# A graph network's adjacency build: scale tables moved ahead of the chunk rows, degree counts and flag moved behind later batches

## What was changed

Four moves in the build's head. VectorE computes the scale tables (L1058 to L1076) ahead of the five chunk rows (L1048 to L1055) instead of behind them. The thresholds for the degrees (`degree_steps`) go from behind batch 0 to behind batch 1 and into columns of `adj` that no early batch writes; their counts on TensorE go from ahead of batch 0 to behind batch 1, and into PSUM bank 7, which nothing else uses at that time. `degrees` goes from behind batch 1 to behind batch 3, the reciprocal of the roots and the flag from behind batches 3 and 2 to behind batch 6; TensorE waits for the flag ahead of its first early sum instead of the first entry transpose. ScalarE takes one square root of a constant ahead of its first slot edges, and the roots of the degrees behind its fifth batch instead of its third.

```diff
-        steps16 = place((WIN + 1) * (WINDOWS + 1) // 2, tall).bitcast(F16)[:, 0:(WIN + 1) * WINDOWS].rearrange(
-            "p (d q) -> p d q", d=WIN + 1)
+        steps16 = [adj[:, 20 + 2 * (d // 3), WINDOWS * (2 + d % 3):WINDOWS * (3 + d % 3)] for d in range(WIN + 1)]
...
-            pe.wait_ge(s_steps, 1)
-            for g in range(WCOLS):
-                for d in range(WIN + 1):
-                    mm = nc.tensor.matmul(ps[0:WQ, 6, g * (WIN + 1) + d:g * (WIN + 1) + d + 1],
-                                          steps16[:, d, g * WQ:(g + 1) * WQ], ones16[:, 0:1], start=True, stop=True)
-            mm.then_inc(s_counted, 1)
+            def degree_counts():
+                pe.wait_ge(s_steps, 1)
+                for g in range(WCOLS):
+                    for d in range(WIN + 1):
+                        mm = nc.tensor.matmul(ps[0:WQ, 7, g * (WIN + 1) + d:g * (WIN + 1) + d + 1],
+                                              steps16[d][:, g * WQ:(g + 1) * WQ], ones16[:, 0:1], start=True, stop=True)
+                mm.then_inc(s_counted, 1)
...
                 pe.wait_ge(s_y, g + 1)
-                if g == 0:
-                    pe.wait_ge(s_flag, 1)
-                else:
+                if g >= 1:
                     pe.wait_ge(s_upd, g)
...
                 multiply(b % 2, b // 2)
                 if b == 1:
+                    degree_counts()
+                if b == 4:
                     degree_total()
...
                     place = b - EARLY_FROM
+                    if place == 0:
+                        pe.wait_ge(s_flag, 1)
...
+            act.wait_ge(s_ident, 2)
+            nc.scalar.activation(root[:, 0:1], ones_col, ACT.Sqrt)
             slot_edges(0)
...
                 evict(b % 2, b // 2)
-                if b == 2:
+                if b == 4:
                     act.wait_ge(s_deg1, 1)
                     nc.scalar.activation(root[0:WQ, :], root[0:WQ, :], ACT.Sqrt).then_inc(s_sqrt, 1)
...
-            for g in range(WCOLS):
-                dve.wait_ge(s_chunk, g + 1)
-                link(V.tensor_scalar(junk[:, g, :], ps[0:WQ, g, 0:CHUNK], wfirst[:, g:g + 1], 0.0, ALU.is_lt, ALU.add,
-                                     accum_out=found[:, g:g + 1]))
...
             dve.wait_ge(s_decay, 16)
             link(V.tensor_scalar(keep, decay, 0.0, -DT, ALU.max, ALU.mult))
...
             V.tensor_scalar(unscale, pow2, 2.0**-SPLIT_TOP * DT, None, ALU.mult).then_inc(s_tab, 1)
 
+            for g in range(WCOLS):
+                dve.wait_ge(s_chunk, g + 1)
+                link(V.tensor_scalar(junk[:, g, :], ps[0:WQ, g, 0:CHUNK], wfirst[:, g:g + 1], 0.0, ALU.is_lt, ALU.add,
+                                     accum_out=found[:, g:g + 1]))
...
                 batch(b % 2, b // 2)
                 if b == 0:
                     norm_factors()
+                if b == 1:
                     degree_steps()
-                if b == 1:
+                if b == 3:
                     degrees()
-                if b == 3:
+                if b == 6:
                     dve.wait_ge(s_sqrt, 1)
                     V.reciprocal(dinv[0:WQ, :], root[0:WQ, :]).then_inc(s_norms, 1)
-                if b == 2:
                     dve.wait_ge(s_degsum, 1)
-                    link(V.tensor_copy(total[0:1, :], ps[0:1, 6, 64:65]))
+                    link(V.tensor_copy(total[0:1, :], ps[0:1, 7, 64:65]))
                     V.tensor_scalar(flag[0:1, 0:1], total[0:1, :], float(EDGES), None, ALU.not_equal).then_inc(s_flag, 1)
```

More of the change, by code:

```diff
@@ L566, in _ @@
                 nc.tensor.transpose(ps[:, g, 0:WQ], wedge[:, g, :], ident[0:WQ, 0:WQ]).then_inc(s_keysT, 1)
-            pe.wait_ge(s_steps, 1)
-            for g in range(WCOLS):
-                for d in range(WIN + 1):
-                    mm = nc.tensor.matmul(ps[0:WQ, 6, g * (WIN + 1) + d:g * (WIN + 1) + d + 1],
-                                          steps16[:, d, g * WQ:(g + 1) * WQ], ones16[:, 0:1], start=True, stop=True)
-            mm.then_inc(s_counted, 1)
+            def degree_counts():
[5 more added lines that the diff above has]
+                mm.then_inc(s_counted, 1)
             def degree_total():
                 pe.wait_ge(s_deg, 1)
-                nc.tensor.matmul(ps[0:1, 6, 64:65], deg_sum[0:WQ, :], ones_col[0:WQ, :], start=True, stop=True
+                nc.tensor.matmul(ps[0:1, 7, 64:65], deg_sum[0:WQ, :], ones_col[0:WQ, :], start=True, stop=True
                                  ).then_inc(s_degsum, 1)
@@ L1076, in _ @@
             V.tensor_scalar(unscale, pow2, 2.0**-SPLIT_TOP * DT, None, ALU.mult).then_inc(s_tab, 1)
+            for g in range(WCOLS):
+                dve.wait_ge(s_chunk, g + 1)
+                link(V.tensor_scalar(junk[:, g, :], ps[0:WQ, g, 0:CHUNK], wfirst[:, g:g + 1], 0.0, ALU.is_lt, ALU.add,
+                                     accum_out=found[:, g:g + 1]))
+                link(V.tensor_scalar(start_f[:, g:g + 1], found[:, g:g + 1], ps[0:WQ, g, CHUNK + 1:CHUNK + 2], 0.0,
+                                     ALU.add, ALU.max))
+                V.tensor_scalar(start_i[:, g:g + 1], start_f[:, g:g + 1], float(EDGES - SLOTS), None, ALU.min
+                                ).then_inc(s_start, 1)
             mv = mean_var[:, :].rearrange("p (k s) -> p k s", s=2)
@@ L1115, in degree_steps @@
                 for d in range(WIN + 1):
-                    last_ = V.tensor_scalar(steps16[:, d, :], key_r, float(LANES * d + 1), None, ALU.is_ge)
+                    last_ = V.tensor_scalar(steps16[d], key_r, float(LANES * d + 1), None, ALU.is_ge)
                 last_.then_inc(s_steps, 1)
@@ L1120, in degrees @@
                 dve.wait_ge(s_counted, 1)
-                sums = ps[0:WQ, 6, 0:WCOLS * (WIN + 1)].rearrange("p (g d) -> p g d", d=WIN + 1)
+                sums = ps[0:WQ, 7, 0:WCOLS * (WIN + 1)].rearrange("p (g d) -> p g d", d=WIN + 1)
                 link(V.tensor_copy(root[0:WQ, :].rearrange("p (g d) -> p g d", d=WIN), sums[:, :, 1:WIN + 1]))
```

## What the kernel has to compute

```python
h = jnp.maximum(_layernorm(x), 0.0)
h = jnp.tanh(h @ W_in + b_in)
deg = jnp.clip(segment_sum(ones, dst), 1.0, None)[:, None]
decay = relu(clearance)
for _ in range(12):
    agg = segment_sum(h[src], dst) / deg
    diff = jnp.tanh(gelu(agg @ W1 + b1) @ W2 + b2)
    h = h + (diff - decay * h) * 0.5
x = x + h
h = jnp.maximum(_layernorm(x), 0.0)
h = relu(gcn_conv(h, src, dst, G1, gb1))      # dinv[src] * dinv[dst] weights, dinv = rsqrt(deg + 1)
x = x + gcn_conv(h, src, dst, G2, gb2)
```

## The kernel as it stood

| | |
|---|---|
| median of 3 runs | 1304.34 us (1304.32 to 1305.17) |
| the profiled execution's own time | 1304.02 us |
| its span in the trace | 1302.3 us |
| busy: TensorE / VectorE / ScalarE / GpSimd | 1255.2 / 401.7 / 299.5 / 43.4 us |
| chain that ended last | PE 88%, DVE 8%, issue 2% |
| in that chain, one-hots of the build (DVE L1162) | 5% |

### Its profile

The page is one execution under the profiler, slowest core; times in us unless marked ns, Lnnn a source line. Parts: engine busy times, 40 slices in busy tenths (PEclk is TensorE's granted clock), DMA queues, the critical chain, the costliest instruction groups (busy, mean ns, idle before and its releaser), DMA issues.

```text
span 1302.3 us, 17275 instructions
## 1 busy us (share of the span) xinstructions
PE 1255.2 (96%) x7194; PEld 707.7 (54%) x7194; DVE 401.7 (31%) x817; ACT 299.5 (23%) x438; POOL 43.4 (3%) x56
## 2 busy tenths in 40 slices
PE   2798999999999999999999999999999999999998
PEld 1666465564564555645655556456564564565545
DVE  7899123131130131311302213113022132382312
ACT  1798222131121121311212213112122131120100
POOL 4800000000000000000000000000000000000000
PEclk7899999999999999999999999999999999999999
DMA  4000100000000000000000000000000000220101
GB/s 99 3 1 1 63 1 1 1 1 0 0 0 0 0 0 0 0 0 0 0 0 0 0 0 0 0 0 0 0 0 0 0 1 17 72 60 1 50 17 34
DMA packets 24553, 13.77 MB, mean 11 GB/s; under 512 B 6174, under 2 KB 23610, under 8 KB 24389
## 3 DMA queue, kind: packets, MB, share of 16 engines
q1 hardware_dynamic: 22334, 11.88, 3.5%
q10 hardware_dynamic: 1782, 1.06, 0.4%
q0 software_dynamic: 400, 0.33, 0.1%
HBM read 9.42 MB, written 3.44 MB: 10 GB/s over the span
## 4 chain that ended last, share of the span: by engine, by line
PE 88%; DVE 8%; issue 2%; ACT 0%; DMA 0%; DVEq 0%; SPq 0%; POOL 0%; ACTq 0%; POOLq 0%
PE ps L711 63%; PE ps L753 10%; PE ps L744 9%; DVE scratch L1162 5%; PE ps L628 3%; PE ps L825 1%; DVE lo L1145 1%; PE ps L561 0%; PE ps L611 0%; PE ps L570 0%; DVE cols L1361 0%; DMA adj<-in_dst_dram 0%; DVE state L1388 0%; PE ps L566 0%; DVE ps L1289 0%
## 5 line engine op out<-in xcount | busy, mean ns | idle before, releaser
L711 PE MATMUL ps<-adj,hi 128*128 128x512 f16 (+2 forms) x2275 | 747.2, 352 | 1.3 <-DVE lo L1145 1.3
L711 PE MATMUL ps<-adj,lo 128*128 128x512 f16 (+2 forms) x2184 | 730.3, 351 | 0.0
L711 PEld LDWEIGHTS ps<-adj,hi 128*128 128x128 f16 x2275 | 220.8, 97 | 228.0 <-issue 14.5
L711 PEld LDWEIGHTS ps<-adj,lo 128*128 128x128 f16 x2184 | 212.4, 97 | 224.1 <-issue 18.2
L1289 DVE TENSOR_TENSOR ps<-ps,bias 128x512 f32<-128x512 f32 (+1 forms) x84 | 53.9, 641 | 532.5 <-PE ps L753 532.5
L949 ACT ACTIVATE scratch<-ps 128x512 f32<-128x512 f32 (+1 forms) x84 | 46.3, 551 | 614.7 <-DVE ps L1289 614.5
L940 ACT ACTIVATE scratch<-ps,b1c,cols 128x512 f32<-128x512 f32 (+2 forms) x168 | 112.0, 724 | 170.7 <-PE ps L744 169.9
L753 PEld LDWEIGHTS ps<-w,scratch 128*128 128x128 f32 x1200 | 144.2, 192 | 8.1
L753 PE MATMUL ps<-w,scratch 128*128 128x128 f32 x1200 | 146.1, 275 | 0.0
L744 PE MATMUL ps<-scratch,w 128*128 128x512 f32 (+2 forms) x336 | 137.8, 538 | 0.0
L1282 DVE TENSOR_TENSOR scratch<-ps,scratch 128x512 f32<-128x512 f32 (+2 forms) x84 | 51.9, 619 | 178.5 <-PE ps L744 131.3
(11 more groups left out here) (143 smaller groups left out, 268.9 us busy)
## 6 DMA issues: line engine op xcount, KB each, us to landing
scratch<-rdeg_scratch SPq DMA_DIRECT2D x1, 1562.5 KB, 9.0
state<-in_x_dram SPq DMA_DIRECT2D x5, 256.0 KB, 3.8
scratch<-in_x_dram SPq DMA_DIRECT2D x5, 256.0 KB, 2.8
x_scratch<-state SPq DMA_DIRECT2D x5, 256.0 KB, 2.8
scratch<-dinv_scratch SPq DMA_DIRECT2D x5, 256.0 KB, 3.8
state<-x_scratch SPq DMA_DIRECT2D x5, 256.0 KB, 2.8
out_dram<-state SPq DMA_DIRECT2D x5, 256.0 KB
adj<-adj ACTq DMA_DIRECT2D x1, 390.6 KB, 9.2
```

The costliest lines, as they stand in the source:

```text
L711: return nc.tensor.matmul(bank, values[:, k, :], adj[:, k, c0:c0 + n], start=is_first, stop=is_last)
```

## On the chip

About level: a run takes 0.27% less time than it did.

| | before | after |
|---|---|---|
| median of 11 runs | 1304.91 us (1303.04 to 1305.90) | 1301.11 us (1300.27 to 1303.13) |
| ratio after/before, 95% interval | | 0.9973 (0.9965 to 0.9981) |
| span of the profiled execution | 1302.3 us | 1298.5 us |

The kernel is faster by 0.27% (0.19 to 0.35%), 3.8 us between the medians and 3.8 us between the spans.

The account below looks back on a forecast made before the run. The prediction took VectorE to bound the kernel where the change acts; 2.0 us from tables plus 2.35 us from degrees, 4.35 us off 1304.34 us, gave about 1300.0 us, range 1298.4 to 1302.2.

Parts of the forecast that it names:

- VectorE bounds the head: Build: VectorE has no idle time after the early batches (9.80 of 9.80 us busy), so earlier head work reaches the kernel's end.
- Tables ahead of the chunk rows: Head: 2.07 us of tables nearly fit VectorE's 1.88 us idle ahead of the chunk rows; counted as 2.0 us gained.
- The proviso: Condition on the tables' 2.0 us: gathered edges land in time for keys asked for 2 us earlier.
- Degrees: Early batches: waits of 1.64 us for counts and 1.41 us for roots go, 0.7 us new waiting; net 2.35 us.
- Sum: Whole kernel: 2.0 us from tables plus 2.35 us from degrees, 4.35 us off 1304.34 us.
- The strongest way to no gain: Behind the head: clock rises four batches later, TensorE bounds those, some 4 us given back, 1304 us; within 0.2% had 0.14.

## Review

### Why the forecast of the time held while its two terms did not

The main cause of the gain: in the kernel before VectorE, which sets the pace of the build, stood idle in its first four batches for 1.64 us (degree counts), 0.41 us (a product of TensorE behind those counts) and 1.41 us (square roots of the degrees), 3.46 us in all; with the counts, the degrees and the roots asked for some batches later, all that is left is one wait of 0.49 us. With the moves of the degrees alone the kernel took 1302.11 us against 1304.91 us before. With only the reciprocal of the roots and the flag beside it asked for two batches sooner in the changed kernel, a wait of 3.23 us came back and the time went from 1301.11 to 1304.76 us, the level of the kernel before; the granted clock fell behind that wait (0.63 instead of 1.00 between 42 and 56 us), so the 3.65 us are not the wait alone.

- **VectorE bounds the head, so its idle time is what there is to gain, and a lead reaches the end.** Right for the changed kernel as profiled, but not in general. The lead that VectorE had at the end of the build, 3.81 us, is the lead at the end of the kernel, 3.8 us. In two other kernels a lead did not come through: with the tables alone moved VectorE was 1.02 us ahead of the kernel before at the first split of the state, behind the ninth batch, and 0.02 us at the second, four batches later; with eight loads of weights moved away 1.15 us ahead of the changed kernel at the first and 0.03 us behind it at the second. In both, the granted clock fell in between (0.72 from 52 to 58 us, 0.76 from 47 to 54 us) and VectorE waited for TensorE.
- **Tables ahead of the chunk rows: 2.0 us, provided the gathered edges land in time.** The proviso failed, and this is the step that was wrong. The tables did fit into the 1.88 us in which VectorE idled ahead of the first chunk row, which did not slip, and the row statistics start 2.35 us earlier; but the keys that follow need the first gather of edges, issued at 12.84 and landed at 20.2 us, and VectorE waits 1.98 us for it. The lead at the first one-hot, the first of the build's comparisons on VectorE, is 0.38 us. With the tables alone moved the kernel took 1305.55 us, 1.0002 times the kernel before. The gather was late because loads of weights were in flight at the same time: with eight of them moved behind the keys there was no wait, the first one-hot started another 1.42 us earlier, and the median was 1299.41 us. In the kernel before, this limit lay hidden under the tables: no idle time stood ahead of the keys, so no row of it named the gather. A landing time was needed there; what stood in the page was a median of five gathers, 3.2 us, and the first took more than twice that, 7.36 us in the changed kernel.
- **Degrees: 3.05 us of waits for counts and roots go, 0.7 us of new ones come, net 2.35 us.** The mechanism was right and the size too small. Both waits that were counted went, a third of 0.41 us went that had not been counted, and the new one, where it was looked for (the fifth batch), cost 0.49 instead of 0.7 us: 2.97 us. From the first one-hot to the first split VectorE gained 3.68 us. The missing 0.7 us is mostly in the one-hots: the eighteen up to the first split take 17.10 us in the kernel before and 16.59 us in the changed one, 0.51 us less; why is not shown.
- **Sum.** 4.35 us forecast, 3.8 measured (2.5 to 4.6 by the interval): one term was 1.6 us too large, the other 1.3 too small, so that the sum came out near is luck; and between the second split and the fifth some 0.65 us were given back that nobody had forecast.
- **What gave 0.65 us back.** GpSimd's 25 row normalisations took 49.18 us instead of 28.21 and ended at 81 instead of 60 us, since VectorE left them fewer gaps: with the wait of 3.23 us for the roots put back they took 23.70 us. While they run, four batches take 7.76 us in the changed kernel; in the kernel before, where they were over, the same turns took 7.54. With the normalisations cut to one column four batches took 7.54 us from the second split on, 22.62 us for three turns; and with the weights moved away, where they ended at 70.6 us, the turn went from 7.84 to 7.53 us as they ended. That the three turns from the second split to the fifth (23.27 against 22.62 us) are longer for this reason is shown; why the four batches behind the first split were 0.43 us shorter than before is not: GpSimd worked on its rows in both kernels then.
- **The strongest way to no gain, a later rise of the clock.** It did not come in the changed kernel: the granted clock went from 0.50 to 1.00 (1.2 and 2.4 GHz) between 41 and 42 us, four earlier than before (45 to 46 us), after TensorE's work of the build had begun at 31.19 instead of 33.50 us; it was busy 12.36 against 10.03 us between 29.7 and 44.2 us. What that added to the gain is open. The danger itself was real: in four of the five kernels of the experiments the clock fell to 0.50 again soon after its rise, and VectorE then waited for TensorE. What decides on that fall is open too: with the tables alone moved TensorE idled 1.76 us ahead of 52.00 before it, and the changed kernel has a gap of 1.76 us ahead of 48.50 and no fall.

### What to carry to other kernels

Let an engine that sets the pace ask for a result some batches after the one that makes it, and look for what the work moved on the other engine delays there (here one wait of 0.49 us). Before counting a block that moves into idle time as a gain, look at what the work behind it needs next, a transfer above all: an engine that is busy right up to a landing shows no wait for it. And a gap closed on one engine can slow another that worked in that gap, as it did GpSimd here.

### What the runs showed of the hardware

- A gather that GpSimd issued while other loads were in flight took 7.36 us from issue to landing; with 0.6 MB of weights moved away, at most 5.7 us (12.84 to 18.56). The Trainium skill, page "DMA: Bandwidth & Descriptors", section "Queues, rings and completion order", says that each DMA engine takes turns between the queues that have work, packet by packet. The runs agree so far as fewer other packets made the gather land earlier; the turns themselves are in no row here.
- GpSimd's time for the same 25 operations went from 28.21 to 49.18 us when VectorE's idle time went, and even operations of one column took 40.28 us, 1.6 us each. VectorE's own turn of four batches went from 7.76 to 7.54 us with the one column. The Trainium skill, page "SBUF — State Buffer", section "Who interferes with whom", says that a VectorE instruction with two inputs in SBUF, as the one-hots have, contends with a GpSimd instruction that reads SBUF, and calls the port pair that they share "an exclusive lock". The traces agree so far as both engines were slower beside each other; GpSimd's time went mostly with VectorE's idle time and less with the width of its operations, VectorE's with the width.
- The granted clock fell behind the build in some profiled kernels and not in others: 0.60 and 0.72 between 130 and 136 us in two profiled kernels and 0.51 between 136 and 138 us in a third, 1.00 in the changed one. Ahead of it TensorE had idled about 0.7 us after each of the last batches and then 1.6 us for the last eviction, in the changed kernel as in the one at 0.60. The kernel with one-column normalisations took 1298.71 us at a mean granted clock of 0.992 and 1303.79 us at 0.986; a difference of 1 us between two medians is small beside that.
